# Normalising the next tile inside the matmul loop of the tile before

## The edit

The row statistics of LN1, their broadcast and the normalisation of a tile's 32 chunks move into the convolution generator, as six more pieces behind its 16 steps. The generator is pumped after each of the blocks 1 to 22, not after every second block. The gate projection reads normalised chunks, so that the correction by the column sums of `CatA` (`caneg`) and the scaling by `sigB` fall away, and the first output block is no longer woven into the normalisation. The bias row is loaded strip by strip (`biasb2`) with the low-rank factors, and the normalisation has a scratch tile of its own (`nrmt`).

```diff
@@ conv_gen, behind its 16 steps
             t_s1 = sy.inc("T", T.matmul(ps[4][0:1, 0:512], onesc[:, :], accS[:, :], start=True, stop=True))
             t_s2 = sy.inc("T", T.matmul(ps[3][0:1, 0:512], onesc[:, :], accQ[:, :], start=True, stop=True))
-            conv_state[2] = t_s1
-            conv_state[3] = t_s2
+            bank_r["accT"] = sy.tok("T")
+            yield
+            tB_T = sy.tok("T")
+            sy.waits("V", [t_s1, t_s2, bank_w.get(("outf", 0)), tB_T])
+            t_mr = vch(V.tensor_scalar_mul, m_row[0:1, :], ps[4][0:1, 0:512], 1.0 / D4)
...
+            sy.wait("S", t_var)
+            sch(S.activation, lnt2, lnt2, AF.Ln)
+            t_sig = sch(S.activation, sigrow, lnt2, AF.Exp, scale=-0.5)
+            sy.waits("T", [bank_r.get(0), bank_r.get(1), sy.tok("V"), t_sig])
+            m1 = sy.inc("T", T.matmul(ps[0][0:128, 0:512], onesr[0:1, :], m_row[0:1, :], start=True, stop=True))
+            m2 = sy.inc("T", T.matmul(ps[1][0:128, 0:512], onesr[0:1, :], sigrow, start=True, stop=True))
...
+            for blk in range(4):
+                yield
+                sy.waits("V", [t_sigB])
+                for it in range(blk * 8, blk * 8 + 8):
+                    cs = slice(it * TT, (it + 1) * TT)
+                    vch(V.tensor_sub, nrmt[:, :], rb[:, cs], mB[:, :])
+                    vch(V.tensor_mul, rb[:, cs], nrmt[:, :], sigB[:, :])
...
+            conv_state[7] = sy.tok("V")
@@ start of a tile (the statistics and their broadcast fall away here)
-            sy.waits("T", [bank_r.get(6), tk_cat])
+            sy.waits("T", [bank_r.get(6), tk_cat, x1tok])
             for it in range(NCH):
-                T.matmul(ps[6][0:36, 0:512], catb[:, it * 36:(it + 1) * 36],
-                         rb[:, it * TT:(it + 1) * TT], start=(it == 0), stop=False)
-            sy.waits("T", [t_mr])
-            t_pj = sy.inc("T", T.matmul(ps[6][0:36, 0:512], caneg[0:1, :], m_row[0:1, :],
-                                        start=False, stop=True))
...
-            for it in range(NCH):
-                cs = slice(it * TT, (it + 1) * TT)
-                vch(V.tensor_sub, nt[:, :], rb[:, cs], mB[:, :])
-                tnq = vch(V.tensor_mul, rb[:, cs], nt[:, :], sigB[:, :])
-                sy.waits("T", [tnq])
-                T.matmul(ps[5][0:128, 0:512], rb[:, it * TT: it * TT + 128],
-                         wtb[0][:, it * 512:(it + 1) * 512], start=(it == 0), stop=False)
@@ output blocks
-                    if not (os == 0 and tb == 0):
-                        for it in range(NCH):
+                    for it in range(NCH):
...
                         if gidx == 1:
                             conv_state[0] = conv_gen(t + 1, [sy.tok("T"), sy.tok("S"), sy.tok("V")])
-                        if gidx % 2 == 1:
-                            conv_pump()
-                        if gidx == 31:
+                        if 1 <= gidx <= 22:
                             conv_pump()
```

More of the change, by code:

```diff
@@ L136, in build_nc @@
         tc = sb("tc", [64, 2], F32)
-        biasrb2 = sb("biasrb2", [1, D4], BF16)
         onesrb = sb("onesrb", [1, 128], BF16)
@@ L163, in build_nc @@
         gdma("GS", onescb[:, :], onescd.ap())
-        tk_bb = gdma("GS", biasrb2[0:1, :], biasd.ap())
         gdma("GS", onesrb[0:1, :], onesrd.ap())
-        t_bB = tk_bb
+        t_bB = sy.tok("GS")
         tk_setup = sy.tok("GS")
@@ L687, in build_nc @@
         bmt2 = sb("bmt2", [32, 1024], BF16)
+        biasb2 = sb("biasb2", [1, 1024], BF16)
         eyeb = sb("eyeb", [128, 128], BF16)
@@ L698, in build_nc @@
         nt = sb("nt", [128, 512], BF16)
+        nrmt = sb("nrmt", [128, 512], BF16)
         ntf = sb("ntf", [128, 512], F32)
         projf = ntf[0:32, 0:TT]
-        caneg = sb("caneg", [1, 36], F32)
         m_row = outf[0][0:1, 0:TT]
@@ L720, in build_nc @@
         bank_r = {}
-        sy.waits("T", [tk_cat, tk_ocb, sy.tok("S"), sy.tok("V")])
-        for it in range(NCH):
[L723 to L728, removed]
         t_ssm = t_ssm + [t_bf]
@@ L736, in build_nc @@
         bmt_war = {}
-        conv_state = [None, None, None, None, None, None, None]
+        conv_state = [None] * 8
         def conv_gen(t, war):
@@ L796, in conv_gen @@
             t_s2 = sy.inc("T", T.matmul(ps[3][0:1, 0:512], onesc[:, :], accQ[:, :], start=True, stop=True))
-            conv_state[2] = t_s1
-            conv_state[3] = t_s2
+            bank_r["accT"] = sy.tok("T")
[3 more added lines that the diff above has]
+            t_mr = vch(V.tensor_scalar_mul, m_row[0:1, :], ps[4][0:1, 0:512], 1.0 / D4)
+            vch(V.tensor_mul, lnt2, m_row[0:1, :], m_row[0:1, :])
+            e_st = vch(V.scalar_tensor_tensor, lnt2, ps[3][0:1, 0:512], 1.0 / D4, lnt2,
+                       OP.mult, OP.subtract)
+            bank_r[4] = e_st
+            bank_r[3] = e_st
+            bank_r["psC"] = e_st
+            t_var = vch(V.tensor_scalar_add, lnt2, lnt2, EPS)
+            sy.wait("S", t_var)
[4 more added lines that the diff above has]
+            m2 = sy.inc("T", T.matmul(ps[1][0:128, 0:512], onesr[0:1, :], sigrow, start=True, stop=True))
+            bank_w[0], bank_w[1] = m1, m2
+            sy.waits("S", [m1, m2])
+            sch(S.copy, mB[:, :], ps[0][0:128, 0:512])
+            t_sigB = sch(S.copy, sigB[:, :], ps[1][0:128, 0:512])
+            bank_r[0] = t_sigB
+            bank_r[1] = t_sigB
+            for blk in range(4):
[5 more added lines that the diff above has]
+                    vch(V.tensor_mul, rb[:, cs], nrmt[:, :], sigB[:, :])
             conv_state[4] = sy.tok("V")
@@ L801, in conv_gen @@
             conv_state[6] = sy.tok("S")
-            bank_r["accT"] = sy.tok("T")
+            conv_state[7] = sy.tok("V")
         def conv_pump():
@@ L863, in bmt_dma @@
             sy.waits("G", [bmt_war.get(os % 2)] + t_postsetup)
-            bmt_tok[os % 8] = gdma(f"GB{os % 2}", bmt2[:, (os % 2) * 512:(os % 2 + 1) * 512],
-                                   AP(BmTd.ap().tensor, (os % 8) * 512, [[D4, 32], [1, 512]]))
+            gdma(f"GB{os % 2}", bmt2[:, (os % 2) * 512:(os % 2 + 1) * 512],
+                 AP(BmTd.ap().tensor, (os % 8) * 512, [[D4, 32], [1, 512]]))
+            bmt_tok[os % 8] = gdma(f"GB{os % 2}", biasb2[0:1, (os % 2) * 512:(os % 2 + 1) * 512],
+                                   AP(biasd.ap().tensor, (os % 8) * 512, [[512, 1], [1, 512]]))
         for t in range(ntile):
@@ L876, in build_nc @@
             rb = r1x[t % 2]
-            t_s1 = conv_state[2]
-            t_s2 = conv_state[3]
             t_conv = conv_state[4]
@@ L881, in build_nc @@
             t_convS = conv_state[6]
+            x1tok = conv_state[7]
             sy.waits("V", [t_convS, t_convT])
@@ L907, in build_nc @@
-            t_pj = sy.inc("T", T.matmul(ps[6][0:36, 0:512], caneg[0:1, :], m_row[0:1, :],
-                                        start=False, stop=True))
[L909 to L917, removed]
+            sy.waits("T", [bank_r.get(6), tk_cat, x1tok])
+            for it in range(NCH):
+                mm = T.matmul(ps[6][0:36, 0:512], catb[:, it * 36:(it + 1) * 36],
+                              rb[:, it * TT:(it + 1) * TT], start=(it == 0), stop=(it == NCH - 1))
@@ L918, in build_nc @@
+            t_pj = sy.inc("T", mm)
             sy.wait("V", t_pj)
             e_pj = vch(V.tensor_copy, projf, ps[6][0:32, 0:512])
[L920 to L924, removed]
+            sy.waits("S", [t_pj, bank_w.get(("outf", 1))])
+            t_ge = sch(S.activation, geexp, ps[6][32:36, 0:512], AF.Exp)
@@ L925, in build_nc @@
+            bank_r[6] = t_ge
             sy.waits("T", [t_ge, tk_oc, bank_r.get(7)])
@@ L934, in build_nc @@
             bank_w[7] = t_b4
-            sy.waits("V", [t_sigB, t_s1, t_s2, t_convS])
-            sy.waits("T", [tk_cat, bank_r.get(5), bank_w.get(("wdma", 0))])
-            for it in range(NCH):
-                cs = slice(it * TT, (it + 1) * TT)
-                vch(V.tensor_sub, nt[:, :], rb[:, cs], mB[:, :])
-                tnq = vch(V.tensor_mul, rb[:, cs], nt[:, :], sigB[:, :])
-                sy.waits("T", [tnq])
-                T.matmul(ps[5][0:128, 0:512], rb[:, it * TT: it * TT + 128],
-                         wtb[0][:, it * 512:(it + 1) * 512], start=(it == 0), stop=False)
-            t_x1 = sy.tok("V")
             sy.waits("V", [t_b4, t_ge])
             t_g4 = vch(V.tensor_mul, gates4, geexp, ps[7][0:4, 0:512])
-            t_g4s = vch(V.tensor_mul, gates4, gates4, sigB[0:4, :])
-            bank_r[7] = t_g4s
-            sy.waits("T", [bank_r[7], t_g4s, tk_e4])
+            bank_r[7] = t_g4
+            sy.waits("T", [bank_r[7], t_g4, tk_e4])
             t_ex = sy.inc("T", T.matmul(ps[7][0:32, 0:512], exp4sb[:, :], gates4, start=True, stop=True))
@@ L965, in build_nc @@
                     bi = 5 + gidx % 3
-                    sy.waits("T", [bank_r.get(bi), tk_w, t_x1, tk_setup, bmt_tok.get(os)])
-                    if not (os == 0 and tb == 0):
```

(8 more changed lines are left out.)

## The program it belongs to

```python
x = _layernorm(x + _L0_attn_ref(x, ...))     # y = irfft(rfft(u) * rfft(K)) + D * u, along the 4096 features
x = _layernorm(x + _L0_ffn_ref(x, ...))

def _L0_ffn_ref(x, W, b, A, Bm, Wr):
    base_out = jnp.einsum('bsi,oi->bso', x, W) + b
    gates = jax.nn.softmax(jnp.einsum('bsi,ei->bse', x, Wr), axis=-1)
    proj_r = jnp.einsum('bsi,eri->bser', x, A)
    lora_out = jnp.einsum('bser,eor->bseo', proj_r, Bm)
    lora_mix = jnp.einsum('bse,bseo->bso', gates * SCALE, lora_out)
    return base_out + lora_mix
```

## Where the time went without the edit

| | before |
|---|---|
| time, median of 2 runs | 1905.45 us (1904.68 to 1906.22) |
| profiled execution, its time | 1921.23 us |
| its span on the slowest core | 1920.2 us (cores: 1882.9 to 1920.2) |
| TensorE matmuls, busy | 1326.2 us (69%) |
| VectorE busy | 607.6 us (32%) |
| ScalarE busy | 266.2 us (14%) |
| chain that ended last, by engine | TensorE 56%, DMA 20%, VectorE 14%, issue 4% |
| chain, by line | output matmuls L969 40%, weight loads from `WT` 9%, output stores 8% |

### Its profile

One profiled execution on the slowest core, in us unless ns is written; L12 is line 12 of the kernel. 1 busy time (PEld: TensorE's weight loads), 2 busy tenths in 40 slices (PEclk: granted clock), 3 DMA queues, 4 the chain that ended last, 5 costly groups with the idle time before them and its releaser, 6 DMA issues.

```text
span 1920.2 us, 16536 instructions; the slowest of 8 cores (1882.9 to 1920.2 us)
## 1 busy us (share of the span) xinstructions
PE 1326.2 (69%) x5660; PEld 551.8 (29%) x5660; DVE 607.6 (32%) x1253; ACT 266.2 (14%) x450; POOL 74.9 (4%) x114
## 2 busy tenths in 40 slices
PE   0153554126978686865699998739999964799980
PEld 0012531001423232311244442114444311344430
DVE  2332216036122222354333233643222264211113
ACT  0020017200211111110112222002222210000000
POOL 3000001000000000000000000000000000000000
PEclk9999999655988888876799998569999966899995
DMA  4000013971599999742434353234453223352404
GB/s 88 6 6 10 1 9 60 199 160 20 72 186 188 190 188 187 199 110 106 158 111 176 111 178 110 54 142 175 113 156 131 89 88 132 133 176 100 166 11 164
DMA packets 83642, 223.69 MB, mean 116 GB/s; under 512 B 12341, under 2 KB 62629, under 8 KB 79206
## 3 DMA queue, kind: packets, MB, share of 16 engines
q0 software_dynamic: 60032, 154.88, 35.0%
q1 hardware_dynamic: 23526, 67.74, 10.2%
HBM read 206.90 MB, written 67.43 MB: 143 GB/s over the span
## 4 chain that ended last, share of the span: by engine, by line
PE 56%; DMA 20%; DVE 14%; issue 4%; ACT 2%; another core or an unknown queue 2%; DVEq 1%; POOL 1%; SPq 0%; ACTq 0%; POOLq 0%
PE ps L969 40%; DMA wtb<-WT 9%; DMA o<-outf 8%; DVE nt L105 3%; DVE r1x L105 3%; DVE outf L105 2%; PE ps L973 2%; PE ps L904 2%; PE ps L976 1%; DVEq L53 1%; PE ps L754 1%; PE ps L282 1%; DVE col L105 1%; DVE g L105 1%
## 5 line engine op out<-in xcount | busy, mean ns | idle before, releaser
L969 PE MATMUL ps<-wtb,r1x 128*128 128x512 bf16 x3968 | 904.2, 387 | 157.5 <-DVE scr L105 157.5
L969 PEld LDWEIGHTS ps<-wtb,r1x 128*128 128x128 bf16 x3968 | 388.0, 99 | 662.1 <-issue 228.7
L105 DVE TENSOR_TENSOR accS<-accS,r1x 128x512 f32<-128x512 f32 x128 | 88.6, 692 | 369.5 <-ACT r1x L110 360.3
L110 ACT CAST carry<-ps 128x512 bf16<-128x512 f32 x64 | 37.5, 587 | 731.0 <-PE ps L756 728.9
L105 DVE BATCH_NORM_STATS2 bnb<-scr 128x6 f32<-128x512 bf16 x128 | 88.8, 694 | 142.7 <-ACT scr L110 130.5
L105 DVE TENSOR_SCALAR outf<-scr,bnagg,sigcol 128x512 f32<-128x512 bf16 x128 | 69.9, 546 | 126.0 <-DMA o<-outf 120.8
L942 PE MATMUL ps<-wtb,r1x 128*128 128x512 bf16 x128 | 67.9, 575 | 47.6 <-DVE r1x L105 47.6
L110 ACT CAST scr<-ps 128x512 bf16<-128x512 f32 x64 | 37.5, 586 | 413.5 <-PE ps L976 333.4
L105 DVE TENSOR_TENSOR accQ<-accQ,uTb 128x512 f32<-128x512 f32 x128 | 88.6, 692 | 18.0 <-DVE accS L105 11.0
L105 DVE TENSOR_TENSOR wtb<-wtb,eyeb 128x128 bf16<-128x128 bf16 x32 | 7.2, 225 | 253.5 <-DMA wtb<-WT 251.0
L110 ACT ACTIVATE uTb<-r1x 128x512 bf16<-128x512 bf16 x128 | 80.7, 631 | 11.7
(11 more groups left out here) (543 smaller groups left out, 744.5 us busy)
## 6 DMA issues: line engine op xcount, KB each, us to landing
wtb<-wscr POOLq DMA_DIRECT2D x24, 4096.0 KB, 14.2
wtb<-WT POOLq DMA_DIRECT2D x8, 4096.0 KB, 40.8
wscr<-wtb SPq DMA_DIRECT2D x8, 4096.0 KB, 16.2
o<-outf SPq DMA_DIRECT2D x128, 256.0 KB, 2.3
uTb<-uT POOLq DMA_DIRECT2D x16, 1024.0 KB, 12.1
g<-cvb_re POOLq DMA_DIRECT2D x1, 1024.0 KB, 6.5
g<-cvb_im POOLq DMA_DIRECT2D x1, 1024.0 KB, 9.7
bmt<-BmTd POOLq DMA_DIRECT2D x32, 32.0 KB, 13.9
```

Of the source, the lines that this page charges most:

```text
L105: t = sy.inc("V", fn(*a, **kw))
L110: t = sy.inc("S", fn(*a, **kw))
L969: T.matmul(ps[bi][0:128, 0:512], rb[:, it * TT + tb * 128: it * TT + (tb + 1) * 128], wtb[par][:, it * 512:(it + 1) * 512], start=(it == 0 ...
```

## On the chip

The edit saved 3.3% of the run time.

The changed kernel takes 1843.76 us (median of 11 runs; the kernel before 1911.02 us, median of 10). The ratio is 0.9668, 95% interval 0.9635 to 0.9702: 3.3% faster, about 63 us. Executions in which one die (four of the eight cores) ran slower are in these medians, but are left out of all ratios, and the 63 us go by the ratio.

The account below looks back on a forecast made before the run. The prediction took the handover between tiles, where TensorE waits on VectorE, to set the end: net 31 us three times, 93 us, less 29 us in tile 0, gives 64 us and 1841 us, range 1812 to 1873 us.

Parts of the forecast that it names:

- The handover, 68 us in place of 110: Behind a tile's last matmul: eviction about 1 us, gate projection 8, gate chain 10, output 49; 42 us less than before.
- What is given back inside the tile, 11 us: Inside each tile: sums and broadcast matmuls cost 6 us, TensorE's wait for the row statistics about 5 us.
- The net gain per handover: At each of three handovers: 42 us less, with 11 us given back, nets 31 us; 93 us in all.
- Late evictions: Busy VectorE evicts late, TensorE waits for a bank, 34 us return per tile; about 1943 us; slower was given 0.04.
- Tile 0, which was to lose the gain of its handover again: Tile 0 starts about 21 us later, its normalisation without matmuls to hide under, and loses about 8 us at weight loads.
- The 8 us for the denser convolution: In tile 0 the denser convolution meets VectorE's waits for weight loads, costing about 8 us by estimate.
- The size of the moved work: VectorE's normalisation of a tile, 32 subtract and multiply pairs, takes 34 us with gaps at the handover.

## Afterwards

### Why the prediction was right

It forecast 1841 us; 1843.76 us was measured, 63 us faster by the ratio where 64 had been forecast.

**The main cause.** The kernel got faster because 34 us of VectorE's normalisation, which TensorE could not get around at a tile's handover, now run under the output matmuls of the tile before. With that normalisation alone put back at the handover, and everything else as changed, the kernel took 1966 us, 110 us more by the ratios to the kernel before. With it left out altogether for tiles 1 to 3, a tile's stretch got 1.6 us shorter (323.5 to 321.9 us): under the matmuls the 34 us cost next to nothing. The timeline shows the same without an experiment: between the end of the gate projection and the end of the last gate matmul, where the normalisation stood with the first output block woven into it, 43.3 us became 7.3 us.

**The handover, 68 us in place of 110.** From the last matmul of a tile to the fourth block of the next, the prediction had TensorE held for 68 us in place of 110. Measured were 69.6 and 68.5 us (tiles 0 to 1 and 1 to 2 on the slowest core), against 109.6 and 110.8; the medians over the cores are 66.5 and 65.7, against 109.2 and 109.4. The sum held because the order of VectorE's program was followed: eviction, projection, gates, then the 49 us of LN2 output, then the eviction for which the fourth block waits. The whole chain moved up by what stood before it. Its terms came out close, and what they were off by offset in part: eviction 0.9 us (forecast 1), projection 7.1 (8), gates 7.3 (10), output 54.3 on the slowest core and 51.2 as median (49). The Trainium skill says (PSUM — Partial Sum Buffer, Engine vs sequencer instructions) that the queues of ScalarE, VectorE and GpSimd are strict first-in, first-out; the trace agrees, with 25.88 us of TensorE waiting for an eviction that stands behind the LN2 output in VectorE's program.

**What is given back inside the tile, 11 us.** From the fourth block of tile 1 to the end of its matmuls, convolution included, it was 1175.7 - 929.0 = 246.7 us, and is 1187.1 - 929.4 = 257.8 us: 11.1 us (medians over the cores: 247.3 and 257.6). A wait of 4.64 us for the statistics is in it; sums, broadcasts and a slower first block behind the wait (9.21 against 7.08 us) are the rest. The net gain per handover, 33 us, was forecast as 31. The steps of the convolution, put after every block, add some of that: with them alone changed the kernel before took 1893.94 us against 1912.74, and two of its stretches from handover to handover were 9.5 and 8.1 us shorter.

**Late evictions.** The prediction named them as the strongest way to a slower kernel: VectorE, normalising 8 pairs per block, would free the banks too late. They did not come about in tiles 1 and 2: behind the statistics, TensorE ran 13 blocks without a wait on any of the eight cores, four of them with 8 pairs on VectorE each. Three banks and 7.5 us per block were enough for VectorE's 8.5 us and its statistics.

**Tile 0, which was to lose the gain of its handover again.** The prediction had it lose 21 us at its start and 8 to VectorE's waits for weight strips, besides the 11 given back in every tile, so that with its handover it came out even (-2 us). The medians over all cores say +8 us, but the runs do not show that this is the change. The stretch goes with the time that three of tile 0's weight strips (3, 5 and 7, counted from 0) took from issue to use. Together they took 136 to 139 us on cores 0 and 1 of the kernel before and 129 to 132 on cores 0 to 3 of the kernel after, and there the stretch is 507 to 511 us; on all other cores they took 119 to 126, and the stretch is 487 to 497. On cores 4 to 7, where the loads were alike, it is 492.7 us before and 492.3 after: even, as forecast. The ratio of all runs says so too: beside two handovers of 33 us, 63 us leave a loss of about 3 for tile 0, with an uncertainty of 6 either way.

That it came out so close is in part luck, since errors of 2 and 3 us offset. On cores 4 to 7 the second block begins 19 us later after the first sums (74.5 against 55.5 us, forecast 21), and from there to the last matmul of tile 0 it is 22.3 us more (351.1 against 328.8 us, forecast 11 + 8 = 19); its handover is 42.1 us shorter (forecast 42). The start is the normalisation with no matmuls to run under: with projection and first block woven into it again in tile 0, the kernel took 1833.42 us, 17 us less by the ratios. The 8 us for the denser convolution cannot be checked singly: with the dense steps alone, the same part of tile 0 got 5.1 us longer on these cores (333.9 against 328.8 us), but the three loads were 14 us shorter together than in the kernel before. With the pairs of tiles 1 to 3 left out of the changed kernel it was 348.4 us, with loads 4 us shorter, so that the normalisation itself is hardly more than 2.7 of the 22.3. How the waits for strips reach TensorE is seen in its rows in the kernel after, on the slowest core:

```profile
708.11 1.86 PE L786 MATMUL ps<-accS,onesc 128*1 128x512 f32 x2 [22.86 <-DVE bnb L105]
...
711.62 7.40 PE L953 MATMUL ps<-wtb,r1x 128*128 128x512 bf16 x32
...
724.13 2.04 PE L804 MATMUL ps<-outf,onesr 1*128 1x512 f32 x2 [4.58 <-DVE bnb L105]
```

The sums matmul needs VectorE's last additions, and VectorE sits in its program at the wait for a strip until 701.31. So TensorE stops ahead of a block that it did during such a wait before, and waits again 4.58 us for the statistics. With the dense steps alone the same stop is there, 18.32 us on the slowest core:

```profile
681.95 1.87 PE L795 MATMUL ps<-accS,onesc 128*1 128x512 f32 x2 [18.32 <-DVE bnb L105]
```

That these stops make up the rest of the 22.3 us was read from the traces and not tried by itself.

**The size of the moved work.** 34 us per tile was taken from the rows, and stayed. The Trainium skill gives two-input operations on 16-bit data twice the base rate at most (VectorE: DVE Perf Modes, The perf-mode tier table); the errata section of the same page of the Trainium skill (The TRN2 errata) gives (N + 151) / 0.96 ns for an add of two float32 operands of N elements, and an estimate that carries this over to 16 bits at twice the rate, (512 / 2 + 151) / 0.96 = 424 ns, agrees with 425 ns in this trace. At that rate the pair could not be shortened in its form, only put elsewhere.

### What to carry to other kernels

Cost a move by the chain of one handover, in the program order of the engine that ends the wait, and not by busy shares: VectorE was busy for a third of the span, and yet 34 us of it per tile stood in TensorE's way at three handovers. Work of a second engine that needs slightly more per block than the block lasts (8.5 against 7.5 us) still hides, if buffers cover the lag and the stretch ends soon. Look separately at the tile that has no tile before it: there a bare normalisation cost 17 us that weaving saves, and a wait of VectorE on a load became a wait of the matmuls where their order depends on it (22.86 us ahead of one sums matmul). And before a difference between two profiles is put down to a change, look whether the loads took alike: on tile 0 this decides between +8 us and nothing.

### What the runs showed of the hardware that was not expected

The weight strips of 4096 KB on tile 0's path (3, 5 and 7, counted from 0) took between 34 and 49 us from issue to use on the eight cores of two kernels, the one after and the one without the pairs of tiles 1 to 3, and the same strip on the same core number differed by up to 10.0 us between the two (strip 7 on core 0, 47.6 and 37.6 us). Tile 0's stretch varies with it between cores: in the kernel after the three took 129 to 132 us on cores 0 to 3, with a stretch of 507 to 511 us, and 119 to 123 us on cores 4 to 7, with 490 to 497 us, while the stretches of the tiles behind it agree within 5 us. Why the loads differ is not shown.

While VectorE normalised alone for 38 us, TensorE's granted clock was 0.53 (near 1.2 GHz, half of 2.4), and the 32 projection matmuls behind it took 9.72 us in place of 7.07: a wait of TensorE cost 2.65 us beyond its own length. The Trainium skill has this as a matter of loop order (TensorE: Matmul & The Clock Gate, Loop structure matters more than you think), and the trace agrees with it in these two numbers.
